# A decoder of sixteen sequences on one core: attention values multiplied ahead, the query product moved into the row-score bank, and the blocks of an iteration put in another order

## The chip, the cores and the metric

The kernel runs on one NeuronCore of a Trainium2 chip. The metric is the device time of one execution in microseconds (us), the median of several. TensorE (PE in the profile, PEld for its weight loads) multiplies matrices into eight PSUM banks; VectorE (DVE), ScalarE (ACT) and GpSimd (POOL) do the elementwise work; SyncE (SP) issues most of the transfers. Each engine takes its instructions strictly in the order in which the program lists them, and waits on semaphores.

## The reference

For each of 16 sequences of 256 tokens by 128 channels (all of f32), in three stages, each added to its input and normalised over the channels:

```python
# 1. state-space layer, per sequence
proj = x @ in_proj_w.T                 # 256 channels and 256 of a gate
u = silu(conv(hs, 4 taps));  dt, Bm, Cm = rms-normalised parts of u @ x_proj_w.T
dt = softplus(dt @ dt_proj_w.T + dt_proj_b)
h = exp(dt * A) * h + dt * u * Bm      # scan over tokens, for 16 states
y = (sum over states of h * Cm + u * D) * silu(gate);  out = y @ out_proj_w.T
# 2. attention of 8 heads of 128 over all keys of the context
...
kh, vh = context @ Wk, context @ Wv
attn = softmax(1.5 * q @ kh.T * 128 ** -0.5)
out = sum over heads of (attn @ vh) @ Wout + bout
# 3. eight experts, the two with the highest sigmoid taken, square(relu(x @ w1)) @ w2
```

The two-sequence shapes of the reference's own parts are fused: the context, 16 rows of 64, is read by every sequence as 1024 keys of 96 channels.

## The kernel before, in words

**Folded weights.** In the prologue `fold` multiplies Wq by Wk and Wv by Wout for each head, so that a head's query is `x1 @ wqk` (96 channels) against the raw context, and its output is `g @ wvo`, where g is the context weighted by the exponentials of the scores.

**One pipeline, written out by hand.** `run_pipeline` calls `iteration(i)` for i from -3 to 17 on every engine. An iteration has eight intervals, h = 0 to 7. It works on five sequences at once: their input projection (jn = i + 3), the front of the state-space layer (jf = i + 2), its scan (js = i + 1), the attention (i), and the experts (jx = i - 1, jo = i - 2). In interval h head g = 8 i + h - 1 is scored and weighed, and head g + 2 is prepared. The order of the blocks within an interval is the order of the lines of each engine's `iteration`; there is no scheduler. SCANS and DECAYS (lines 32 and 34) say which of the 16 states are scanned, and which decays computed, in which interval and in which of its three places.

**Preparing a head.** `queries` (L498 to L500) multiplies x1 by wqk, split into two halves of reduced precision each (names ending in hi and lo), into bank `qz`. ACT copies it to `q_hi` (L734), DVE subtracts to get `q_lo` (L1069). `row_scores` (L438) multiplies q_hi by all 1024 keys for 128 queries at a time into `sm`, two banks wide; DVE takes each row's maximum (`row_max`, L997); the second 128 queries overwrite the first in `sm` and so wait for the first maximum. PE then transposes the maxima (L618) and ACT copies them as a 97th row of q_hi (L823), which subtracts them from the scores.

**Scoring and weighing.** `scores` makes the transposed scores of two heads for 128 keys (three products, L416 to L418) in one of two banks `st`; ACT exponentiates them into `p_t` (L654). `weigh` (L426) sums over the keys, in full f32, the context rows with a column of ones (`ctx_1`, 97 columns, the stationary operand) against `p_t` (512 columns: two heads by 256 queries), in bank `gb`, over eight calls for a pair of heads. ACT copies that sum to `g_t` (L758); PE multiplies it by `wvo` (L582, 129 columns, the last the sum of the exponentials) into `qz`, the same bank as the query's; DVE takes the reciprocal (L1125) and adds the head to `acc` (L1132). The next query waits until that addition is done, and the product with wvo waits until q_lo is taken.

**The rest.** Bank `mf` serves all other products in a fixed order. DVE runs the scans (`scan`, L971), POOL makes their input (L863) and multiplies the state by C (L870), DVE sums over the states (`add_state`, L982). In interval 4 DVE ranks the experts (L1082 to L1157), in interval 0 it convolves (L1035, L1039), in intervals 2 and 6 it takes the moments of the normalisations.

Of the kernel before, what the change touches and what calls it, by code (L numbers as in the profile page):

```python
# [5 lines left out]
F32 = mybir.dt.float32  # L6
# [6 lines left out]
I = 256  # L13
CT = I // 128
N = 16
# [16 lines left out]
SCANS = [(4, None, None), (5, 6, None), (7, 8, 9), (10, 11, 12), (None, None, 13), (14, 15, None), (None, None, 0), (1, 2, 3)]  # L32

DECAYS = [(5, None, None), (6, 7, None), (8, 9, 10), (11, 12, 13), (14, None, None), (15, None, None), (None, 0, 1), (2, 3, 4)]
# [71 lines left out]
def decoder(nc, d, out):  # L106
    with ExitStack() as ctx:
# [6 lines left out]
        def sem(name):  # L114
# [5 lines left out]
        gb = psum("gb", [128, 512])  # L120
        qz = psum("qz", [128, 512])
# [4 lines left out]
        last_outs = [gb, qz, mf, gb]  # L126
# [14 lines left out]
        ctx_t = sb("ctx_t", [CD, KEYS])  # L141
        key_hi = sb("key_hi", [CD + 1, KEYS], F32R)
        key_lo = sb("key_lo", [CD + 1, KEYS], F32R)
        ctx_1 = sb("ctx_1", [128, KT, CD + 1])
        wqk = sb("wqk", [128, HEADS, CD])
        wqk_hi = sb("wqk_hi", [128, HEADS, CD], F32R)
        wqk_lo = sb("wqk_lo", [128, HEADS, CD], F32R)
        wvo = sb("wvo", [CD + 1, HEADS, H + 1])
# [3 lines left out]
        w1 = sb("w1", [128, E * W])  # L152
# [20 lines left out]
        step_s = sb("step_s", [128, CT, L])  # L173
# [9 lines left out]
        y = sb("y", [128, CT, L])  # L183

        res1 = sb("res1", [128, QT, H])
# [18 lines left out]
        g_t = sb("g_t", [CD + 1, 2, L])  # L204
        rden = sb("rden", [128, QT])
        acc = sb("acc", [128, QT, H])
# [10 lines left out]
        tied_earlier = sb("tied_earlier", [128, QT, E, E])  # L217
        ahead = sb("ahead", [128, QT, E, E])
# [6 lines left out]
        relu = sb("relu", [128, 2, L])  # L225
        hid = sb("hid", [128, 2, L])
        acc2 = sb("acc2", [128, QT, H])
        out_tok = sb("out_tok", [128, QT, H])
# [7 lines left out]
        others_loaded = sem("others_loaded")  # L236
        consts_set = sem("consts_set")
        wvo_zeroed = sem("wvo_zeroed")
# [13 lines left out]
        fold_set = sem("fold_set")  # L252
        x_t_loaded = sem("x_t_loaded")
# [53 lines left out]
        g_full = sem("g_full")  # L307
        g_t_ready = sem("g_t_ready")
# [17 lines left out]
            (wv_t[:, :, :], d["wv_t"]), (wo[:, :, :], d["wo"]), (out_w[:, :, :], d["out_w"]), (ctx_1[:, :, 0:CD], d["ctx"]),  # L326
            (bout[:, 0, :], d["bout"].partition_broadcast(128)), (bout[:, 1, :], d["bout"].partition_broadcast(128)),
            (router_w[:, :], d["router_w"]), (earlier[:, :, :, :], d["earlier"].partition_broadcast(128)),
            (w1[:, :], d["w1"]), (w2[:, :, :], d["w2"]),
        ]  # L330
        FRONT, OTHERS = 16 * len(front_loads), 16 * len(other_loads)
        CONSTS = 8
# [51 lines left out]
        def _(pe):  # L384
# [18 lines left out]

            def scores(g, h, c):

                kt, pair = CH * (h % 2) + c, (h // 2) % 2
                if isinstance(g, int) and g == 0 and c == 0:
                    pe.wait_ge(key_lo_set, 1)
                if kt == 0:
                    pe.wait_ge(row_ready, g + 2)  # L410
                    pe.wait_ge(q_lo_ready, g + 2)
# [8 lines left out]
            def weigh(g, h, c, pairs):  # L420
                kt = CH * (h % 2) + c
                pe.wait_ge(p_ready, CH * g + c + 1)
                if kt == 0:
                    if due(pairs):
                        pe.wait_ge(g_t_ready, pairs)
                m = mm(gb[0:CD + 1, :], ctx_1[:, kt, :], p_t[:, kt, :, :].rearrange("p a q -> p (a q)"), start=kt == 0, stop=kt == KT - 1)  # L426
                if kt == KT - 1:
                    m.then_inc(g_full, 1)
# [41 lines left out]
            def last_experts(jx):  # L470
# [8 lines left out]
                pe.wait_ge(g_t_ready, B * HEADS // 2)  # L479
# [10 lines left out]
            def queries(i, g, h, nh):  # L490

                if h == HEADS - 1:
                    pe.wait_ge(mf_drained, use("x1", i + 1))
                if isinstance(g, int) and g < 0:
                    pe.wait_ge(wqk_lo_set, 1)
                if due(past := g - 2):
                    pe.wait_ge(acc_added, past)
                mm(qz[0:CD, 0:L], wqk_hi[:, nh, :], x1_hi[:, :], start=True, stop=False)  # L498
                mm(qz[0:CD, 0:L], wqk_hi[:, nh, :], x1_lo[:, :], start=False, stop=False)
                mm(qz[0:CD, 0:L], wqk_lo[:, nh, :], x1_hi[:, :], start=False, stop=True).then_inc(q_full, 1)  # L500

            def iteration(i):
                jn, jf, js, jx = i + 3, i + 2, i + 1, i - 1
                for h in range(HEADS):
# [4 lines left out]
                    pairs = HEADS // 2 * i + (h - LAG) // 2  # L509
                    if valid_head(g):  # L510
                        scores(g, hd, 0)
                    if valid(js) and h == 7:
                        pe.wait_ge(normed[0], QT * (js + 1))
                        bank_free("x1", js)
                        for qt in range(QT):
                            m = nc.tensor.transpose(mf[:, 128 * qt:128 * qt + 128], x1[:, qt, :], ident[:, :])
                        m.then_inc(mf_full, 1)
                    if valid_head(g - 1):
                        weigh(g - 1, (hd - 1) % HEADS, 2, pairs)
                    if valid_head(g + 2) and h < HEADS - 1:  # L520
                        queries(i, g, h, nh)
                    if valid(jf) and h == 3:
                        pe.wait_ge(xd_sq_ready, jf + 1)
                        bank_free("mean", jf)
                        mm(mf[0:G3, 0:L], group_mean[:, :], xd_sq[:, :], start=True, stop=True).then_inc(mf_full, 1)
                    if valid(jf) and h == 4:
                        pe.wait_ge(xn_ready, jf + 1)
                        bank_free("dt", jf)
                        for ct in range(CT):
                            m = mm(mf[:, L * ct:L * ct + L], dt_w[:, 128 * ct:128 * ct + 128], xn[0:R, :], start=True, stop=True)  # L530
                        m.then_inc(mf_full, 1)
                    if experts and h in (5, 6, 1):
                        shared_hidden(je, HIDDEN_AT[h])
                    if valid_head(g):
                        scores(g, hd, 1)
                    if valid_head(g + 2) and h == HEADS - 1:
                        queries(i, g, h, nh)
                    if valid_head(g + 2) and h < HEADS - 1:
                        row_scores(g + 2, nh, 0)
                    if valid_head(g - 1):  # L540
                        weigh(g - 1, (hd - 1) % HEADS, 3, pairs)
                    if valid_head(g):
                        scores(g, hd, 2)
                    if valid_head(g + 2) and h == HEADS - 1:
                        row_scores(g + 2, nh, 0)
                    if valid_head(g + 2) and h < HEADS - 1:
                        row_scores(g + 2, nh, 1)

                    if valid(jx) and h == 3:
                        pe.wait_ge(normed[1], QT * (jx + 1))  # L550
                        bank_free("x2", jx)
# [700 lines left out]
```

## Time and profile before

| | |
|---|---|
| median of 3 runs | 1585.43 us (1584.96 to 1586.05) |
| the profiled execution, whole | 1584.36 us |
| its span in the trace | 1582.6 us |
| PE busy, of the span | 1351.5 us, 85% |
| DVE busy | 1330.4 us, 84% |
| ACT busy | 932.9 us, 59% |
| POOL busy | 866.0 us, 55% |
| mean granted clock of PE | 0.947 of full speed (2.4 GHz) |

Busy time is the union of an engine's instructions; the matmuls' ends are modelled. What ended a wait is inferred from semaphores.

### The profile page before, as it was taken

Reading aid. Unit: us, or ns where it says so; the run is one execution under the profiler, and the core shown is the slowest. Engines: PE = TensorE matmul, PEld = TensorE weight load, DVE = VectorE, ACT = ScalarE, POOL = GpSimd, SP = SyncE. Lnnn points to the kernel's source line nnn. Section 1 sums busy time; section 2 is a strip of 40 time slices with the busy share of each in tenths; the row PEclk is TensorE's granted clock in tenths of the full one; section 3 lists DMA queues with packets and bytes.
Section 4 is the critical chain, followed back from the end, with each engine's and each line's share of the span. In section 5 each row is a group of like instructions: output and inputs, shape, how many; then the busy total and the mean of one; then the engine's idle time right before and its main releaser. Section 6 shows DMA issues by size and latency. Waiting matters only on the chain.

```text
span 1582.6 us, 19664 instructions
## 1 busy us (share of the span) xinstructions
PE 1351.5 (85%) x5696; PEld 876.9 (55%) x5696; DVE 1330.4 (84%) x2308; ACT 932.9 (59%) x2074; POOL 866.0 (55%) x621
## 2 busy tenths in 40 slices
PE   4148989999898988989898998989899898999996
PEld 3025656555565656556565655646565564656664
DVE  4988898988889898888989888898988889787443
ACT  4446656656566665665666566566656656654443
POOL 3777665655566465556646655664655666463000
PEclk9558999999999999999999999999999999999998
DMA  7031202030210203021120302111030201200000
GB/s 232 4 114 35 80 12 100 4 111 8 81 37 22 93 4 111 7 81 37 36 79 4 111 7 81 37 39 76 4 111 7 81 34 41 75 4 1 4 1 7
DMA packets 33931, 79.75 MB, mean 50 GB/s; under 512 B 4864, under 2 KB 16448, under 8 KB 33824
## 3 DMA queue, kind: packets, MB, share of 16 engines
q1 hardware_dynamic: 33376, 78.29, 14.7%
q8 instruction: 47, 0.77, 0.2%
q14 instruction: 60, 0.49, 0.1%
q10 hardware_dynamic: 448, 0.20, 0.1%
HBM read 75.86 MB, written 2.62 MB: 50 GB/s over the span
## 4 chain that ended last, share of the span: by engine, by line
PE 40%; DVE 32%; issue 15%; ACT 5%; POOL 1%; DVEq 0%; ACTq 0%; POOLq 0%
PE gb L426 13%; DVE hst L971 11%; PE sm L438 5%; DVE ysum L982 5%; DVE mx L997 4%; PE st L416 3%; PE st L417 3%; PE st L418 3%; PE mf L455 3%; DVE acc L1132 2%; DVE vz L1035 2%; PE qz L582 2%; ACT da L662 2%; DVE acc L1023 1%; ACT x L674 1%
## 5 line engine op out<-in xcount | busy, mean ns | idle before, releaser
L870 POOL TENSOR_TENSOR hc<-hst,c_all 128x512 f32<-128x512 f32 x248 | 324.8, 1310 | 453.1 <-DVE hst L971 453.1
L426 PE MATMUL gb<-p_t,ctx 128*97 128x512 f32 x1024 | 538.2, 607 | 0.1
L971 DVE TENSOR_TENSOR_SCAN hst<-da,db 128x512 f32<-128x512 f32 x256 | 392.3, 1533 | 26.0 <-issue 21.7
L863 POOL TENSOR_TENSOR db<-dtu,b_all 128x512 f32<-128x512 f32 x256 | 391.6, 1533 | 1.3
L997 DVE TENSOR_REDUCE mx<-sm 128x1 fp32r<-128x1024 f32 x256 | 311.3, 1216 | 77.3 <-PE sm L438 77.3
L654 ACT ACTIVATE p_t<-st 128x512 f32<-128x512 f32 x512 | 302.0, 590 | 71.2 <-PE st L418 67.6
L416 PE MATMUL st<-q_hi,key_hi 97*128 97x512 f32 x512 | 321.4, 628 | 0.6 <-issue 0.6
L662 ACT ACTIVATE da<-dt,a_neg 128x255 f32<-128x255 f32 x512 | 229.0, 498 | 23.0 <-POOL dt L905 22.7
L438 PE MATMUL sm<-key_hi,q_hi 96*128 96x512 f32 x512 | 180.1, 434 | 51.2 <-DVE mx L997 45.2
L417 PE MATMUL st<-q_lo,key_hi 97*128 97x512 f32 x512 | 204.6, 400 | 0.0
L418 PE MATMUL st<-q_hi,key_lo 97*128 97x512 f32 x512 | 202.8, 396 | 0.0
L426 PEld LDWEIGHTS gb<-p_t,ctx 128*97 128x97 f32 x1024 | 156.4, 168 | 39.2 <-issue 6.2
L982 DVE TENSOR_TENSOR ysum<-ysum,hc 128x512 f32<-128x512 f32 x256 | 172.3, 673 | 0.1
L823 ACT ACTIVATE q_hi<-sm 1x256 fp32r<-1x256 f32 x128 | 48.1, 376 | 184.4 <-PE sm L618 184.1
L416 PEld LDWEIGHTS st<-q_hi,key_hi 97*128 97x128 f32 x512 | 98.3, 192 | 94.6 <-issue 52.3
L438 PEld LDWEIGHTS sm<-key_hi,q_hi 96*128 96x128 f32 x512 | 87.4, 197 | 106.8 <-issue 86.9
L417 PEld LDWEIGHTS st<-q_lo,key_hi 97*128 97x128 f32 x512 | 99.0, 193 | 56.6 <-issue 51.7
L734 ACT ACTIVATE q_hi<-qz 96x256 fp32r<-96x256 f32 x128 | 48.6, 380 | 112.3 <-PE qz L500 111.9
L582 PEld LDWEIGHTS qz<-wvo,g_t 97*128 97x128 f32 x512 | 78.1, 195 | 62.6 <-issue 60.8
L418 PEld LDWEIGHTS st<-q_hi,key_lo 97*128 97x128 f32 x512 | 97.4, 190 | 21.7
L681 ACT ACTIVATE relu<-mf 128x512 f32<-128x512 f32 x60 | 35.9, 598 | 97.9 <-PE mf L447 97.9
L498 PE MATMUL qz<-x_hi,wqk_hi 128*96 128x256 f32 x128 | 60.6, 473 | 34.1 <-DVE acc L1132 33.2
(156 smaller groups left out, 1932.0 us busy)
## 6 DMA issues: line engine op xcount, KB each, us to landing
b_all<-bc_rows SPq DMA_DIRECT2D x64, 512.0 KB, 6.4
c_all<-bc_rows SPq DMA_DIRECT2D x64, 512.0 KB, 7.4
x_t<-in_x_t SPq DMA_DIRECT2D x16, 128.0 KB, 2.0
x_tok<-in_x SPq DMA_DIRECT2D x16, 128.0 KB, 2.1
out<-out_tok SPq DMA_DIRECT2D x16, 128.0 KB, 4.7
w<-in_w SPq DMA_DIRECT2D x2, 512.0 KB, 6.6
p_t<-in_wq_t SPq DMA_DIRECT2D x1, 512.0 KB, 6.3
p_t<-in_wo SPq DMA_DIRECT2D x1, 512.0 KB, 7.7
```

Source lines behind the costliest of these rows:

```text
L416: mm(st[c % 2][:, :], key_hi[:, ks], hi, start=True, stop=False)
L417: mm(st[c % 2][:, :], key_hi[:, ks], lo, start=False, stop=False)
L418: mm(st[c % 2][:, :], key_lo[:, ks], hi, start=False, stop=True).then_inc(st_full, 1)
L426: m = mm(gb[0:CD + 1, :], ctx_1[:, kt, :], p_t[:, kt, :, :].rearrange("p a q -> p (a q)"), start=kt == 0, stop=kt == KT - 1)
L438: m = mm(sm[:, 512 * k:512 * k + 512], q_hi[0:CD, (h // 2) % 2, h % 2, 128 * qt:128 * qt + 128], key_hi[0:CD, 512 * k:512 * k + 512], star ...
L654: fn(p_t[:, CH * (h % 2) + c, :, :], st[c % 2][:, :].rearrange("p (a q) -> p a q", a=2), ACT.Exp).then_inc(p_ready, 1)
L662: m = fn(da[:, n % RING, ct, 1:L], dt[:, ct, 1:L], ACT.Exp, scale=a_neg[:, ct, n:n + 1])
L863: tt(db[:, n % RING], dtu[:, :, :], b_all[:, n:n + 1, :].to_broadcast([128, CT, L]), ALU.mult).then_inc(db_ready, 1)
L870: tt(hc[:, n % RING], hst[:, n % RING], c_all[:, n:n + 1, :].to_broadcast([128, CT, L]), ALU.mult).then_inc(hc_ready, 1)
L971: v.tensor_tensor_scan(rows, decays, drives, 0.0, ALU.mult, ALU.add).then_inc(scan_done, 1)
L982: v.tensor_tensor(ysum[:, :, :], ysum[:, :, :], hc[:, n % RING], ALU.add).then_inc(ysum_done, 1)
L997: v.tensor_reduce(mx[:, qt, CD:CD + 1], sm[:, :], AX.X, ALU.max).then_inc(max_ready, 1)
```

## The change: what it does

1. **Values multiplied ahead.** `values`, for all 1024 keys and 8 heads the context times wvo with a column of ones, is computed once in the prologue (`fold_values`, `copy_values`: a key tile at the end of each interval of iteration -1). `weigh` takes a 128x128 block of `p_t` as the stationary operand and 129 columns of `values` as the moving one, and sums head outputs and denominators directly into two banks `z`, one for each head of a pair. The copy to g_t, the product with wvo and the bank `gb` are gone.
2. **The query in the row-score bank.** `queries` writes to the first 256 columns of `sm`. It now waits for the previous head's maxima to have been copied (`row_ready`), and `row_scores` for q_lo, not q_hi, since it overwrites the query.
3. **Heads added in pairs** in the odd intervals (`add_heads`), where interval 1 and interval 3 on use two halves of `acc`; POOL starts the sum in interval 1, not 3.
4. **Another order of the blocks** in each interval, on PE, ACT and DVE, with state 4 moved from the first to the second place of interval 0 and the decays of states 0 to 4 one place earlier.
5. Memory that is used only in the prologue is reused later, and the experts' first weights are loaded by ACT after the fold, into a part of `p_t`.

```diff
-SCANS = [(4, None, None), (5, 6, None), ...
+SCANS = [(None, 4, None), (5, 6, None), ...
-DECAYS = [..., (None, 0, 1), (2, 3, 4)]
+DECAYS = [..., (0, 1, 2), (3, 4, None)]
...
+            def fold_values(kt):
+                for f in range(2):
+                    if kt:
+                        pe.wait_ge(values_set, 2 * kt - 1 + f)
+                    mm(st[f][:, :], ctx_t[:, 128 * kt:128 * kt + 128], wvo[:, 4 * f:4 * f + 4, :]..., start=True, stop=True).then_inc(values_full, 1)
...
-            def weigh(g, h, c, pairs):
+            def weigh(g, h, c):
                 kt = CH * (h % 2) + c
                 pe.wait_ge(p_ready, CH * g + c + 1)
-                if kt == 0:
-                    if due(pairs):
-                        pe.wait_ge(g_t_ready, pairs)
-                m = mm(gb[0:CD + 1, :], ctx_1[:, kt, :], p_t[:, kt, :, :]..., start=kt == 0, stop=kt == KT - 1)
+                for a in range(2):
+                    if kt == 0 and due(past := g - 1 + a):
+                        pe.wait_ge(acc_added, past)
+                    for qt in range(QT):
+                        m = mm(z[a][:, qt, :], p_t[:, kt, a, 128 * qt:128 * qt + 128], values[:, kt, h - h % 2 + a, :],
+                               start=kt == 0 and qt == 0, stop=kt == KT - 1 and qt == QT - 1)
+                    if kt == KT - 1:
+                        m.then_inc(z_full, 1)
...
             def row_scores(g, h, qt):
-                pe.wait_ge(q_hi_ready, g + 1)
                 if qt == 0:
-                    if due(past := g):
-                        pe.wait_ge(row_ready, past)
+                    pe.wait_ge(q_lo_ready, g + 1)
...
             def queries(i, g, h, nh):
-                if due(past := g - 2):
-                    pe.wait_ge(acc_added, past)
-                mm(qz[0:CD, 0:L], wqk_hi[:, nh, :], x1_hi[:, :], start=True, stop=False)
+                if due(past := g + 2):
+                    pe.wait_ge(row_ready, past)
+                mm(sm[0:CD, 0:L], wqk_hi[:, nh, :], x1_hi[:, :], start=True, stop=False)
...
+                    elif h == 2:
+                        scores_0()
+                        query()
+                        scores_1()
+                        weigh_before_2()
+                        row_scores_0()
+                        weigh_before_3()
+                        scores_2()
+                        row_scores_1()
+                        weigh_0()
+                        scores_3()
+                        channel_projection()
+                        transpose_max()
+                        weigh_0_late_and_1()
+                        values_of_prologue()
...
+                    def add_heads():
+                        if valid_head(g - 2) and hd % 2 == 0:
+                            for a in range(2):
+                                dve.wait_ge(z_full, g - 1 + a)
+                                v.reciprocal(rden[:, a, :], z[a][:, :, H]).then_inc(rden_ready, 1)
...
```

The lists of calls for the other seven intervals, and for ACT and DVE, are written in the same way.

The first place is DVE's queue in interval 4 of a full iteration, from q_lo of the next head to the ranking of the experts (`mx` is a row maximum, `hst` a scan, `prob`, `above`, `tied` the ranking). Before:

```order
L1069 TENSOR_TENSOR q_lo<-qz,q_hi 96x256
L1082 TENSOR_SCALAR den_logit<-ex_logit 128x16
L1084 RECIPROCAL prob<-den_logit 128x16
L1088 TENSOR_TENSOR above<-prob 128x128
L1089 TENSOR_TENSOR tied<-prob 128x128
L997 TENSOR_REDUCE mx<-sm 128x1 x2
L1125 RECIPROCAL rden<-qz 128x2
L1132 SCALAR_TENSOR_TENSOR acc<-qz,rden,acc 128x128 x2
L1142 TENSOR_TENSOR tied_earlier<-tied,earlier 128x128
```

And in the changed kernel:

```order
L1447 TENSOR_TENSOR q_lo<-sm,q_hi 96x256
L1368 TENSOR_REDUCE mx<-sm 128x1
L1467 TENSOR_SCALAR den_logit<-ex_logit 128x16
L1469 RECIPROCAL prob<-den_logit 128x16
L1473 TENSOR_TENSOR above<-prob 128x128
L1474 TENSOR_TENSOR tied<-prob 128x128
L1368 TENSOR_REDUCE mx<-sm 128x1
L1551 TENSOR_TENSOR tied<-tied,earlier 128x128
```

The first maximum stands ahead of the ranking, the second behind its first half, and the addition of the head (two rows) is in the next interval.

The second place is PE's queue in the same interval, from the dt projection to the transposed maxima. Before, with the product with wvo (`qz<-wvo,g_t`) and both halves of the row scores (`sm<-key_hi,q_hi`) ahead of it:

```order
L438 MATMUL sm<-key_hi,q_hi 128x512 x2
L426 MATMUL gb<-p_t,ctx 97x512
L416 MATMUL st<-q_hi,key_hi 128x512
L417 MATMUL st<-q_lo,key_hi 128x512
L418 MATMUL st<-q_hi,key_lo 128x512
L438 MATMUL sm<-key_hi,q_hi 128x512 x2
L445 MATMUL mf<-x_hi,w_hi 128x256
L446 MATMUL mf<-x_lo,w_hi 128x256
L447 MATMUL mf<-x_hi,w_lo 128x256
```

And in the changed kernel, from the query (`sm<-x_hi,wqk_hi` and on) through the weighing to the first half of the row scores:

```order
L507 MATMUL sm<-x_hi,wqk_hi 96x256
L508 MATMUL sm<-x_lo,wqk_hi 96x256
L509 MATMUL sm<-x_hi,wqk_lo 96x256
L550 MATMUL mf<-xn,dt_w 128x256 x2
L424 MATMUL st<-q_hi,key_hi 128x512
L425 MATMUL st<-q_lo,key_hi 128x512
L426 MATMUL st<-q_hi,key_lo 128x512
L436 MATMUL z<-values,p_t 128x129 x4
L448 MATMUL sm<-key_hi,q_hi 128x512 x2
```

A weighing is now four products of 129 columns where it was one of 512, the query and the row scores share `sm`, and a weighing of the head before stands between them.

## Rows read from the trace of the kernel before

**Rows 1.** Busy time by stretch (stretch, length, PE, PEld, DVE, ACT, POOL, clock, DMA).

```profile
637.20:729.30 92.10, 82.24 (x354) 53.42 (x354) 81.80 (x143) 57.56 (x130) 54.36 (x40) 0.98 0.16 51
...
1462.30:1555.00 92.70, 90.26 (x387) 57.83 (x388) 39.91 (x96) 41.80 (x84) 1.46 (x2) 1.00 0.01 2
```

**Rows 2.** Busy time by stretch, intervals 2, 3, 4 and 6, cut at q_lo.

```profile
669.83:681.67 11.84, 9.72 (x39) 5.95 (x38) 11.69 (x25) 8.44 (x23) 8.52 (x6) 1.00 0.00 0
681.67:695.07 13.40, 10.81 (x45) 6.43 (x44) 11.80 (x16) 8.18 (x22) 9.88 (x8) 1.00 0.08 23
695.07:709.62 14.55, 11.99 (x54) 8.38 (x53) 10.97 (x27) 7.26 (x15) 3.50 (x4) 0.88 0.61 199
...
719.57:732.65 13.08, 11.94 (x57) 7.81 (x56) 10.64 (x24) 9.23 (x22) 8.62 (x8) 1.00 0.21 66
```

**Rows 3.** DVE's waits in that iteration (us in total, times, longest).

```profile
DVE mx L997 <- PE sm L438: 4.1, 6, 1.4
DVE rden L1125 <- PE qz L582: 1.7, 1, 1.7
DVE x_lo L1061 <- ACT x_hi L731: 1.7, 1, 1.7
DVE hst L971 <- issue: 1.6, 1, 1.6
```

**Rows 4.** PE in order of time, interval 5 (start, length, [idle before]).

```profile
712.12 1.02 PE L426 MATMUL gb<-p_t,ctx 128*97 128x512 f32 x2
712.98 0.61 PE L582 MATMUL qz<-wvo,g_t 97*128 97x129 f32 x4
713.42 1.06 PE L455 MATMUL mf<-w,hid 128*128 128x128 f32 x8
```

**Rows 5.** DVE and PE in order of time, interval 4.

```profile
698.22 1.21 DVE L997 TENSOR_REDUCE mx<-sm 128x1 fp32r<-128x1024 f32 x1
...
699.58 1.19 PE L438 MATMUL sm<-key_hi,q_hi 96*128 96x512 f32 x2 [2.56 <-DVE mx L997]
...
700.80 1.22 DVE L997 TENSOR_REDUCE mx<-sm 128x1 fp32r<-128x1024 f32 x1 [1.38 <-PE sm L438]
```

**Rows 6.** Busy time by stretch, after that wait one iteration earlier.

```profile
607.50:610.90 3.40, 3.40 (x10) 2.55 (x11) 1.23 (x1) 0.86 (x2) 0.00 (x0) 0.56 1.02 392
```

**Rows 7.** Row scores and a head's addition in order of time, intervals 7, 0.

```profile
643.71 1.22 DVE L997 TENSOR_REDUCE mx<-sm 128x1 fp32r<-128x1024 f32 x1 [0.89 <-PE sm L438]
...
645.42 0.38 ACT L823 ACTIVATE q_hi<-sm 1x256 fp32r<-1x256 f32 x1 [0.98 <-PE sm L618]
...
646.57 0.16 DVE L1125 RECIPROCAL rden<-qz 128x2 f32<-128x2 f32 x1
...
647.29 1.23 DVE L971 TENSOR_TENSOR_SCAN hst<-da,db 128x512 f32<-128x512 f32 x1
```

**Rows 8.** A query and its copy in order of time, interval 1.

```profile
658.24 0.36 PE L498 MATMUL qz<-x_hi,wqk_hi 128*96 128x256 f32 x1 [1.30 <-DVE acc L1132]
...
658.87 0.38 ACT L734 ACTIVATE q_hi<-qz 96x256 fp32r<-96x256 f32 x1 [2.16 <-PE qz L500]
```

**Rows 9.** ACT in order of time, from interval 2 to 3.

```profile
677.96 0.87 ACT L674 ACTIVATE out_tok<-acc,shift,rstd 128x128 f32<-128x128 f32 x2
...
679.21 0.20 ACT L667 ACTIVATE lvar<-mean_var 128x2 f32<-128x2 f32 x1 [0.39 <-DVE mean_var L1005]
...
680.08 0.59 ACT L654 ACTIVATE p_t<-st 128x512 f32<-128x512 f32 x1
```

**Rows 10.** Weight loads by line (busy us, mean ns of one).

```profile
L582 PEld LDWEIGHTS qz<-wvo,g_t 97*128 97x128 f32 x512 | 78.1, 195 | 62.6 <-issue 60.8 <-ACT g_t L758 1.8
```

**Rows 11.** DVE by line, iteration 6 (busy us, mean ns of one).

```profile
L971 DVE TENSOR_TENSOR_SCAN hst<-da,db 128x512 f32<-128x512 f32 x16 | 24.5, 1531 | 1.6 <-issue 1.6
```

**Rows 12.** Busy time by stretch, iteration -1.

```profile
44.00:107.00 63.00, 14.33 (x34) 8.64 (x35) 57.55 (x63) 25.25 (x58) 46.18 (x29) 0.50 0.22 72
```

**Rows 13.** ACT in order of time at the end.

```profile
1553.86 0.58 ACT L758 ACTIVATE g_t<-gb 97x512 f32<-97x512 f32 x1
```

More of the change, by code:

```diff
@@ L518, in iteration @@
[L518 to L551, printed above, removed]
-                        for qt in range(QT):
-                            m = nc.tensor.transpose(mf[:, 128 * qt:128 * qt + 128], x2[:, qt, :], ident[:, :])
-                        m.then_inc(mf_full, 1)
@@ L620, in iteration, with scores_0, transpose_x1 @@
-                    if valid_head(g):
-                        weigh(g, hd, 1, pairs)
+                    def scores_0():
+                        if valid_head(g):
+                            scores(g, hd, 0)
+                    def transpose_x1():
+                        if valid(js) and h == 7:
+                            pe.wait_ge(normed[0], QT * (js + 1))
+                            bank_free("x1", js)
+                            for qt in range(QT):
+                                m = nc.tensor.transpose(mf[:, 128 * qt:128 * qt + 128], x1[:, qt, :], ident[:, :])
+                            m.then_inc(mf_full, 1)
@@ new lines, in first_layer_early, with gate_projection @@
+                    def first_layer_early():
+                        if experts and h == 4:
+                            shared_hidden(je, HIDDEN_AT[h])
+                    def gate_projection():
+                        if valid(jf) and h == 0:
+                            bank_free("gate", jf)
+                            for ct in range(CT):
+                                m = mm(mf[:, L * ct:L * ct + L], in_w[:, I + 128 * ct:I + 128 * ct + 128], x_t[:, :], start=True, stop=True)
+                            m.then_inc(mf_full, 1)
@@ new lines, in router_logits, with second_layer @@
+                    def router_logits():
+                        if valid(jx) and h == 3:
+                            bank_free("router", jx)
+                            for qt in range(QT):
+                                m = mm(mf[:, E * qt:E * qt + E], x2_t[:, 128 * qt:128 * qt + 128], router_w[:, :], start=True, stop=True)
+                            m.then_inc(mf_full, 1)
+                    def second_layer():
+                        if experts and h in OUTS_AT:
+                            shared_outs(je, OUTS_AT[h])
@@ new lines, in input_projection, with scores_3 @@
+                    def input_projection():
+                        if valid(jn) and h == 7:
+                            pe.wait_ge(x_t_loaded, 16 * (jn + 1))
+                            bank_free("hs", jn)
+                            for ct in range(CT):
+                                m = mm(mf[:, L * ct:L * ct + L], in_w[:, 128 * ct:128 * ct + 128], x_t[:, :], start=True, stop=True)
+                            m.then_inc(mf_full, 1)
+                    def scores_3():
+                        if valid_head(g):
+                            scores(g, hd, 3)
```

1120 lines of the change are left out of this document (754 added, 366 removed).

## The prediction

> **What bounds the kernel now.** I read the busy time by stretch first. The x1 transposes repeat at 637.2 and 729.3 us, so a full iteration takes 92.1 us; there are 15 of that kind (i = 0 to 14, the first somewhat shorter), then one without scans, a prologue of some 100 us and a short tail. In a full iteration PE is busy 82.2 us and DVE 81.8; in the one without scans PE is busy 90.3 of 92.7 and DVE 39.9 [rows 1]. So the end of the run belongs to PE, and the fifteen iterations to two engines that are each nearly full and wait for one another in turn.
>
> The intervals show the turns. I cut them where DVE begins q_lo. In interval 2 DVE is busy 11.69 of 11.84 us and PE 9.72; in interval 4 DVE is busy 10.97 of 14.55, in interval 6 10.64 of 13.08 [rows 2]. Since DVE's work does not get less by this change, the period is DVE's busy time and its waits. The waits by engine put names to these: 4.1 us on row scores for a maximum, 1.7 on the product with wvo, 1.7 on x1_hi, 1.6 before a scan: 9.1 us of the 10.3 that DVE does not work [rows 3]. The rest is gaps of some 0.05 us between small instructions.
>
> **The change, part by part.**
>
> *The sums over the values.* A weighing before takes from 712.12 to 712.98, 0.86 us for 2 passes of 512 columns. The product with wvo has just the shape of the new products, 129 columns: 4 passes from 712.98 to 713.42, 0.11 us each [rows 4]. A new weighing has 8 such passes, 0.88 us: +0.02 us, 32 times in an iteration, +0.6 us of PE. The product with wvo goes, 8 x 0.44 = 3.5 us, and 4 copies to g_t of 0.58 us each [rows 13] on ACT, which is busy 57.6 of 92.1 us [rows 1]. PE gets 2.9 us per iteration less. Bounds: at the old 0.86 the gain is 3.5; if each pass waits for its own weight load it is a large loss (a rival below).
>
> *Interval 4.* Here the old order shows its cost. DVE takes the first maximum at 698.22, behind the ranking; PE stands idle 2.56 us for it, then DVE waits 1.38 us for the second scores [rows 5] and 1.74 for the product with wvo, the 1.7 of [rows 3]. One iteration earlier the granted clock over the 3.4 us behind that idle stretch is 0.56, near the lower of its two levels, 1.2 GHz [rows 6], so PE also works at half speed when it is needed. The new order takes the first maximum ahead of the ranking and lets the ranking run while PE makes the second scores. Nothing of the 9.1 us need remain in this interval but a new wait, next.
>
> *The query in the row-score bank.* The wait added is that row scores overwrite the query and so follow q_lo. Where a maximum is DVE's very next instruction, DVE stands still from the end of q_lo to the scores. The nearest row is the turn from the first maximum to the second, 0.89 us with PE at hand [rows 7]. In intervals 0, 4, 6 and 7 the order has the maximum next: 4 x 0.89 = 3.6 us. In 1, 3 and 5 a scan stands between, and in 2 two sets of moments, and these cover it. Behind the waiting row scores on PE are a weighing and the third scores, which PE makes up later in those intervals, as it is the less loaded there.
>
> The other half of the ring is from the second maximum to the next q_lo. From the end of a maximum at 644.93 ACT's copy of the row starts 0.49 us later and takes 0.38 [rows 7]; from the query's start to its copy's start are 0.63 us, and the copy takes 0.38 [rows 8]: 1.9 us, some 2.1 with a semaphore's delay or two. DVE must have that much work behind the second maximum. It has the convolutions in interval 0, a scan and two experts in 1, two scans in 3, ranking, scan and experts in 4, more in 5 and 6. It is short in 2 and 7, with one scan and its sum. In 7 I take 0.4 us of waiting. In 2 ACT has the outputs, 0.87 us, and the moments and squares, from 679.21 to 680.08, another 0.87 [rows 9], ahead of the next exponential and then the copy of the query: DVE would wait 0.4 to 1.3 us, and I take 0.9, the middle.
>
> *Around x1* (intervals 6 and 7) the residual's chain of moments, normalisation, transpose, halves and query stays as long as it was. It costs 1.7 us of waiting before [rows 3]; in the new order three decays stand ahead of the inverse deviation on ACT, and the query then waits for the low half. I take 1.3, between nothing and the 1.7.
>
> *Heads added in pairs.* One head's reciprocal and additions take 0.72 us, from 646.57 to 647.29 [rows 7]; they move between intervals and sum to the same. The wait of 1.7 goes, as a pair's sum is finished behind the first maximum. PE's next pair waits for both additions: in the odd intervals it has scores and the second row scores to do first.
>
> *Sum for one iteration:* 9.1 out, 3.6 + 0.4 + 0.9 + 1.3 = 6.2 in: -2.9 us, a period of 89.2. Fifteen give -43.5. PE's 82.2 less 2.9 stays below that.
>
> *The rest.* The iteration without scans is PE's: -2.9. In the tail a copy of 0.58 us and a product of 0.44 leave the chain behind the last exponentials: -1. The prologue gets 16 products of 512 columns for the values, and 16 copies, at the end of each interval of iteration -1. There PE is busy 14 of 63 us, ACT 25 and DVE 58, at clock 0.50 [rows 12]; at half clock a product is 2 x 0.86 us, so 28 us for PE and some 10 for ACT (0.6 each, like a copy to g_t). Most lies beside DVE's scans. But ACT's decays stand behind copies that wait for PE, the experts' weights are loaded while ACT waits, and the last tile stands before the first head. Between nothing and 12 us I take +5.
>
> In all -43.5 - 2.9 - 1 + 5 = -42.4 on the profiled execution's 1584.36: 1542. The median shown is 1.1 above that execution. I say **1542 us**. With the waits put in at 4.0 (only the four turns and 0.4) and at 8.3 (ring and x1 at their ends, and 0.9 for interval 7), the same sum gives 1509 and 1574.
>
> **The rivals.**
>
> *More is gained, as the waits and the slow scans cover one another.* A scan of 512 columns takes 1.23 us at 647.29 [rows 7], but the 16 of an iteration have a mean of 1.531 [rows 11]: 16 x 0.30 = 4.8 us are stretch. If the new waits let POOL finish first, some of that is not paid. Half of it gives -2.4 x 15 = -36: 1506. For it: POOL is busy 54 of 92 us [rows 1], so much of DVE's work lies beside it. Against: POOL's work stays the same. The Trainium skill, "SBUF — State Buffer", section "Who interferes with whom", says that a VectorE instruction with two inputs in SBUF contends with a GpSimd instruction that reads SBUF, whichever starts first making the other wait; by that rule a scan that waits for its scores anyway lets POOL go first. The lengths of the scans agree with it, though no row shows the cause. 20%.
>
> *The ring takes it all back.* One turn of the bank is 2.1 us to q_lo, 0.4 for it, 0.89, 1.2, 0.89, 1.2: some 6.7 us, and 1.4 more with two heads' additions between the maxima. Of 11.1 us that leaves 3 to 4.4 for three engines to come to their part late, each behind pieces of 0.86 (a weighing) to 1.8 us (a scan and its sum) that it cannot break off. From 2.9 / 8 = 0.36 us more per interval the gain is gone. At 0.8 more, half a piece, the period is 95.6: 1542 + 96 = 1638. For it: DVE and ACT already wait 0.89 and 0.98 us for this bank with less in it [rows 7]. Against: the order places them just so that something covers each. 12%.
>
> *Nothing much.* The waits move to other places and come to nearly 9 again: 1575 to 1590. 10%, of which 4 within the measurement.
>
> *Each pass waits for its weights.* A weight load of 128 columns takes 195 ns [rows 10], more than the 107 that 129 columns need twice over at full clock. If loads did not overlap, a weighing would take 8 x 0.195 = 1.56 us: +22 us per iteration, and PE's 82.2 would come to 101: 1584 + 15 x 9 + 19 + 5 = 1743. But the product with wvo makes 4 passes in 0.44 us with those same loads [rows 4], so they overlap, and the experts' eight behind it too. The Trainium skill, "TensorE: Matmul & The Clock Gate", section "Back-to-back issue gap", speaks against the change: in a stream of loads and products it gives about 81 ns for 128 columns and about 131 for 512, so four small ones would cost 2.5 times one large one. By that ratio a weighing would take 2.1 us; by the rows 0.88. The rows are of full precision and of this kernel, and I hold to them. 3%.
>
> **How the numbers follow.** The forecast, 1509 to 1574, has 55%; the rivals 20, 12, 10 and 3. From 1490 to 1592 leaves out a fifth: the best of the first rival, most of the ring and all of the last. About 0.2%, 3 us, is what a measurement can tell from no change. Faster: 55 + 20 + 6 = 81%; within it 4%; slower 15%.
>
> **What would show it.** An iteration of 88 to 91 us; DVE busy as before with some 6 to 7 us of waits, four of them for row scores near 0.9; no idle PE of 2.5 us in interval 4 and a clock near 1 there; weighings of eight passes 0.86 to 0.90 us apart. I am wrong if a maximum or q_lo waits over a microsecond in most intervals, if the passes are near 0.2 us, or if scans take much less than 1.5 in the mean.

## The result, and the profile after

The changed kernel takes 1488.6 us in the median (1486.3 to 1491.6, 4 runs) where the kernel before takes 1585.7 beside it: a ratio of 0.9385, 95% interval 0.9363 to 0.9406. It is faster by 97 us. The forecast of 1542 had 43 of these, and its range ended at 1490, 1.4 us above the measured time.

Where the time came from is read at the x1 transposes, of which there are 32: kernel after, PE on that tile, durations (ns, least/median/most) and first and last start.

```profile
L528 PE MATMUL mf<-ident,x x32: 270/273/335, 100.1 to 1376.3; 128*128 128x128 f32 x32
```

Before, they start from 98.9 to 1462.5. So the prologue is 1.2 us longer, the fifteen full iterations take 1276.2 us where they took 1363.6 (-87.4), and from the last transpose to the end of the span it is 113.5 us in place of 120.1 (-6.6). Together that is the -92.8 of the two spans, 1489.8 against 1582.6.

Engines' busy time of the whole span after:

```profile
PE 1313.1 (88%) x8288; PEld 1116.1 (75%) x8288; DVE 1278.2 (86%) x2306; ACT 896.6 (60%) x2026; POOL 840.0 (56%) x621
```

This row holds the miss. DVE's busy time fell by 52.2 us, from 1330.4, with 2306 instructions where it had 2308. What the span has beyond DVE's busy time fell from 252.2 to 211.6, by 40.6. The forecast was 0 and 42.4. The two add up to the span by definition; what busy time is worth in time is for the experiments.

Busy time by stretch, kernel after: one full iteration from q_lo to q_lo, then its interval 3 and the interval 4 behind it (columns as in [rows 1]).

```profile
579.99:665.22 85.23, 78.56 (x516) 67.68 (x515) 78.16 (x144) 54.83 (x125) 52.54 (x40) 1.00 0.14 55
654.41:665.22 10.81, 10.26 (x66) 8.62 (x66) 10.28 (x16) 7.20 (x19) 8.71 (x7) 1.00 0.12 47
...
665.22:675.55 10.33, 9.56 (x66) 8.31 (x65) 8.25 (x23) 6.87 (x14) 4.64 (x5) 1.00 0.70 261
```

Against [rows 1] this iteration is 6.9 us shorter, DVE 3.6 us less busy and PE 3.7. Interval 4 went from 14.55 to 10.33 us, at clock 1.00 where it had 0.88, and interval 3 from 13.40 to 10.81 [rows 2]. DVE's waits in the iteration, after (total, times, longest):

```profile
DVE mx L1368 <- PE sm L448: 4.5, 5, 1.6
DVE q_lo L1447 <- ACT q_hi L933: 0.8, 1, 0.8
DVE shift L1382 <- ACT rstd L860: 0.3, 1, 0.3
DVE wqk_then_y L1517 <- PE mf L614: 0.2, 1, 0.2
```

That is 5.8 us where [rows 3] had 9.1 and the forecast 6.2. The waits came out nearly as worked out. The rest is in how long DVE's instructions took. By line over the whole run, first before, then after (busy us, mean ns):

```profile
L971 DVE TENSOR_TENSOR_SCAN hst<-da,db 128x512 f32<-128x512 f32 x256 | 392.3, 1533 | 26.0 <-issue 21.7 <-POOL db L863 4.1
...
L1039 DVE SCALAR_TENSOR_TENSOR vz<-hs,chan,vz 128x256 f32<-128x256 f32 x96 | 55.6, 635 | 0.0
...
L1035 DVE TENSOR_SCALAR vz<-hs,chan 128x256 f32<-128x256 f32 x32 | 33.4, 1083 | 1.1 <-ACT hs L848 1.1
...
L1089 DVE TENSOR_TENSOR tied<-prob 128x128 f32<-128x128 f32 x16 | 18.3, 1146 | 0.0
...
L1088 DVE TENSOR_TENSOR above<-prob 128x128 f32<-128x128 f32 x16 | 15.0, 941 | 0.6
...
L1066 DVE SCALAR_TENSOR_TENSOR gs<-vz,gs 128x512 f32<-128x512 f32 x16 | 11.6, 728 | 0.0
```

```profile
L1342 DVE TENSOR_TENSOR_SCAN hst<-da,db 128x512 f32<-128x512 f32 x256 | 381.0, 1489 | 4.8 <-POOL db L1235 4.2 <-issue 0.6
...
L1410 DVE SCALAR_TENSOR_TENSOR vz<-hs,chan,vz 128x256 f32<-128x256 f32 x96 | 40.3, 483 | 0.0
L1406 DVE TENSOR_SCALAR vz<-hs,chan 128x256 f32<-128x256 f32 x32 | 28.5, 930 | 2.6 <-ACT hs L1100 2.6
L1442 DVE SCALAR_TENSOR_TENSOR gs<-vz,gs 128x512 f32<-128x512 f32 x16 | 26.8, 1676 | 0.0
...
L1473 DVE TENSOR_TENSOR above<-prob 128x128 f32<-128x128 f32 x16 | 4.7, 292 | 0.6
...
L1474 DVE TENSOR_TENSOR tied<-prob 128x128 f32<-128x128 f32 x16 | 4.6, 284 | 0.0
```

The two compares of the ranking (`above`, `tied`) took 33 us before and 9 after, the convolutions (`vz`) 89 and 69, the scans 392 and 381; `gs`, a step of the gate, went the other way, from 11.6 us to 26.8.

Why one instruction takes 0.15 us here and 1.03 there is seen beside POOL. Kernel after, DVE and then POOL in order of time, first a shift of interval 2 with POOL idle, then intervals 6 and 7:

```profile
645.40 0.15 DVE L1382 SCALAR_TENSOR_TENSOR shift<-mean_var,rstd 128x2 f32<-128x2 f32 x1
...
694.11 1.03 DVE L1382 SCALAR_TENSOR_TENSOR shift<-mean_var,rstd 128x2 f32<-128x2 f32 x1 [0.34 <-ACT rstd L860]
...
697.67 1.68 DVE L1442 SCALAR_TENSOR_TENSOR gs<-vz,gs 128x512 f32<-128x512 f32 x1
...
704.22 0.67 DVE L1353 TENSOR_TENSOR ysum<-ysum,hc 128x512 f32<-128x512 f32 x1
704.80 1.21 DVE L1368 TENSOR_REDUCE mx<-sm 128x1 fp32r<-128x1024 f32 x1
705.93 2.04 DVE L1342 TENSOR_TENSOR_SCAN hst<-da,db 128x512 f32<-128x512 f32 x1
```

```profile
693.85 1.27 POOL L1242 TENSOR_TENSOR hc<-hst,c_all 128x512 f32<-128x512 f32 x1 [1.52 <-DVE hst L1342]
...
697.51 1.29 POOL L1242 TENSOR_TENSOR hc<-hst,c_all 128x512 f32<-128x512 f32 x1 [1.16 <-DVE hst L1342]
698.76 1.73 POOL L1235 TENSOR_TENSOR db<-dtu,b_all 128x512 f32<-128x512 f32 x1
...
704.37 1.27 POOL L1242 TENSOR_TENSOR hc<-hst,c_all 128x512 f32<-128x512 f32 x1 [3.88 <-DVE hst L1342]
705.60 1.29 POOL L1235 TENSOR_TENSOR db<-dtu,b_all 128x512 f32<-128x512 f32 x1
```

The shift, on two columns, ends at 695.14, 0.02 us after POOL's product (695.12). gs starts 0.16 us after the start of a product that ends at 698.80, and ends 0.55 us after that end. The scan starts at 705.93 beside a product that ends at 706.89, and ends 1.08 us after that end. Without POOL in the way the three take 0.15, 0.72 and 1.22 us, so each ends about its own length, less 0.13 to 0.17 us, after POOL's product. The sum ysum and the maximum, which read PSUM, keep their 0.67 and 1.21 us beside POOL's product. So in these rows a DVE instruction with its operands in SBUF stood until POOL's running instruction was over. POOL stands in the same way: its product at 698.76, begun while gs was running, takes 1.73 us where the others take 1.27 to 1.29. The Trainium skill, "SBUF — State Buffer", section "Who interferes with whom", gives this rule: with two SBUF inputs on DVE and reads by GpSimd, whoever issues first holds the shared port for the whole instruction. The rows agree.

The passes of the new weighing, kernel after, PE in order of time:

```profile
574.11 1.95 PE L436 MATMUL z<-values,p_t 128*128 128x129 f32 x16
575.81 0.39 PE L664 MATMUL sm<-ident_r,mx 128*97 128x128 f32 x2
```

Sixteen passes from 574.11 to 575.81 are 0.106 us each and 0.85 a weighing, against 0.88 forecast and 0.86 before [rows 4]. Four small passes cost what one large one did. The ratio of 2.5, worked out from the Trainium skill, "TensorE: Matmul & The Clock Gate", section "Back-to-back issue gap", which the prediction cited, doesn't hold for these rows.

### The profile page after: what moved, and what is told of

The parts are those of the page before. It is cut to its first block, busy times and chain, and to the rows that moved or that the text cites. A ratio compares the mean times of both kernels' runs of the same rounds, so it can differ in the third digit from the quotient of the medians.

```text
span 1489.8 us, 24400 instructions
## 1 busy us (share of the span) xinstructions
PE 1313.1 (88%) x8288; PEld 1116.1 (75%) x8288; DVE 1278.2 (86%) x2306; ACT 896.6 (60%) x2026; POOL 840.0 (56%) x621
## 3 DMA queue, kind: packets, MB, share of 16 engines
q8 instruction: 66, 1.08, 0.3%
## 4 chain that ended last, share of the span: by engine, by line
PE 42%; DVE 21%; ACT 17%; issue 11%; POOL 2%; DVEq 0%; ACTq 0%; POOLq 0%
PE z L436 15%; DVE hst L1342 5%; PE st L424 5%; ACT da L853 5%; PE st L425 4%; PE st L426 4%; DVE mx L1368 4%; PE sm L448 3%; ACT p_t L845 3%; DVE ctx_then_acc L1394 2%; DVE ysum L1353 2%; POOL db L1235 2%; DVE vz L1410 2%; DVE vz L1406 2%; PE mf L465 1%
## 5 line engine op out<-in xcount | busy, mean ns | idle before, releaser
L436 PEld LDWEIGHTS z<-values,p_t 128*128 128x128 f32 x4096 | 523.5, 193 | 28.3 <-ACT p_t L845 0.5
L436 PE MATMUL z<-values,p_t 128*128 128x129 f32 x4096 | 538.7, 277 | 0.0
L1235 POOL TENSOR_TENSOR db<-dtu,b_all 128x512 f32<-128x512 f32 x256 | 397.5, 1556 | 1.3
L1342 DVE TENSOR_TENSOR_SCAN hst<-da,db 128x512 f32<-128x512 f32 x256 | 381.0, 1489 | 4.8 <-POOL db L1235 4.2
L1368 DVE TENSOR_REDUCE mx<-sm 128x1 fp32r<-128x1024 f32 x256 | 311.2, 1216 | 84.7 <-PE sm L448 82.0
L845 ACT ACTIVATE p_t<-st 128x512 f32<-128x512 f32 x512 | 294.2, 589 | 132.1 <-PE st L426 131.6
L424 PE MATMUL st<-q_hi,key_hi 97*128 97x512 f32 x512 | 237.5, 464 | 14.9 <-ACT q_hi L1063 13.1
L853 ACT ACTIVATE da<-dt,a_neg 128x255 f32<-128x255 f32 x512 | 222.5, 498 | 9.6 <-POOL dt L1280 9.6
L933 ACT ACTIVATE q_hi<-sm 96x256 fp32r<-96x256 f32 x128 | 48.6, 379 | 114.6 <-PE sm L509 113.2
L1447 DVE TENSOR_TENSOR q_lo<-sm,q_hi 96x256 fp32r<-96x256 f32 x128 | 52.7, 411 | 44.5 <-ACT q_hi L933 44.3
L872 ACT ACTIVATE wvo_then_layers<-mf 128x512 f32<-128x512 f32 x60 | 35.6, 594 | 84.9 <-PE mf L457 84.9
L1505 DVE SCALAR_TENSOR_TENSOR ctx_then_acc<-z,rden,ctx_then_acc 128x128 f32<-128x128 f32 x256 | 78.0, 346 | 6.6
```

The costliest lines, as they stand in the source:

```text
L424: mm(st[c % 2][:, :], key_hi[:, ks], hi, start=True, stop=False)
L436: m = mm(z[a][:, qt, :], p_t[:, kt, a, 128 * qt:128 * qt + 128], values[:, kt, h - h % 2 + a, :], start=kt == 0 and qt == 0, stop=kt == KT ...
L845: fn(p_t[:, CH * (h % 2) + c, :, :], st[c % 2][:, :].rearrange("p (a q) -> p a q", a=2), ACT.Exp).then_inc(p_ready, 1)
L853: m = fn(da[:, n % RING, ct, 1:L], dt[:, ct, 1:L], ACT.Exp, scale=a_neg[:, ct, n:n + 1])
L1235: tt(db[:, n % RING], dtu[:, :, :], b_all[:, n:n + 1, :].to_broadcast([128, CT, L]), ALU.mult).then_inc(db_ready, 1)
L1342: v.tensor_tensor_scan(rows, decays, drives, 0.0, ALU.mult, ALU.add).then_inc(scan_done, 1)
```

## The experiments

Theory S: beyond the waits, the gain is time in which DVE stood behind POOL. Theory O: the order carries the gain. Theory P: PE's shorter work and the free banks carry it.

**The old order, whole and by engine.** Four kernels keep the changed kernel's values, banks and pairs, and call the blocks of every interval in the order of the kernel before, on all three engines (old_all) or on one; the scans' places go with DVE's order and the decays' with ACT's. On DVE:

```diff
-                    if h == 0:
-                        low_query()
-                        row_max_0()
...
+                    low_x1()
+                    scan_a_of_next()
+                    gate_log()
+                    low_query()
...
```

> The changed kernel (values folded, query in the row-score bank, heads in pairs) with the order of the kernel before in every interval on PE, ACT and DVE, scans and decays placed as before. Theory O (the order on DVE frees its instructions from POOL's work and removes the turns): the parts alone give little, 1560 to 1610 us; DVE busy back at about 1330 us, the two compares of the ranking back at 0.9 to 1.1 us each. Theory P (PE has less to do and the banks are free: the parts give it, the order hardly matters): 1485 to 1515 us.

> The changed kernel with only DVE's order as before (PE and ACT as changed). Theory O: most of what the old order costs in all is DVE's part, within 20 us of the kernel with the old order on all engines, 1550 to 1610 us, DVE busy near 1330 us. Theory P: within 15 us of the changed kernel's 1489.

> The changed kernel with PE's order alone as before (ACT and DVE as changed). If the order on DVE is what counts (theory O): 1490 to 1530 us. If PE's order carries the row scores past the weighings (theory P): 1540 to 1600 us, with waits for row scores over 1.5 us in several intervals.

> The changed kernel with ACT's order and decays alone as before (PE and DVE as changed). PE's old order costs 161 us and DVE's 95; on ACT the copy of the query then stands behind the first exponential in every interval. If the ring through the row-score bank is what an order keeps short, each microsecond on ACT counts like one on PE: 1530 to 1600 us. If ACT has slack (busy 55 of 85 us): 1489 to 1510 us.

| order as before on | median, us | ratio to before (95%) | DVE busy, us | compares, mean ns |
|---|---|---|---|---|
| all three | 1678.3 | 1.0564 (1.0524 to 1.0604) | 1302.8 | 706, 349 |
| PE | 1649.9 | 1.0404 (1.0388 to 1.0419) | 1257.0 | 292, 284 |
| DVE | 1584.1 | 0.9989 (0.9979 to 0.9998) | 1316.0 | 939, 1231 |
| ACT | 1526.9 | 0.9631 (0.9616 to 0.9645) | 1252.9 | 292, 284 |

Theory P falls. Theory O falls where it names DVE: PE's order costs more than DVE's, and DVE's alone, though in its range, is 94 us from all three and not within 20. ACT's lies 3 us below the range of the ring. Values and banks in the old order lose 92 us against the kernel before, more than the 52 of the rival in which the ring takes it back. The old order on PE, DVE or ACT alone costs 161, 95 and 38 us against the changed kernel, all three together 190. That they don't add up fits a ring through the row-score bank that is long when any one engine comes late; no run takes this apart. With PE's old order DVE stands before q_lo, kernel old_pe by line:

```profile
L1350 DVE TENSOR_TENSOR q_lo<-sm,q_hi 96x256 fp32r<-96x256 f32 x128 | 53.7, 419 | 211.2 <-ACT q_hi L836 210.6
```

That wait is 44.5 us in the changed kernel. ACT's copy of the query, which it waits for, itself waits 293.5 us for PE's query product there, against 113.2. Here DVE's busy time is lower than in the changed kernel and the run 161 us longer, so a small busy time by itself is no gain. Which of PE's moved blocks carries the 161 us was not tried. DVE's old order alone brings 38 of the 52 us of DVE's busy time back, 25 of them in the compares; with all three old orders 25 come back. The convolutions take 68 to 71 us in all four runs, against 89 before. So with PE and ACT as changed the order on DVE decides the compares, but not the convolutions; no run shows which part of the change shortened those.

**One block moved, in either kernel.**

In the kernel before, interval 4 on DVE, the first maximum goes ahead of the ranking:

```diff
+                        row_max(g + 2, 0)
                         v.tensor_scalar(den_logit[:, :, :], ex_logit[:, :, :], 1.0, None, ALU.add).then_inc(route, 1)
...
                         v.tensor_tensor(tied[:, :, :, :], other, own, ALU.is_equal).then_inc(route, 1)
-                        row_max(g + 2, 0)
```

> The kernel before with one edit: in interval 4 DVE takes the first maximum ahead of the ranking. Theory O: the two compares fall from about 1.0 us to 0.3 each (1.5 to 1.8 us an iteration) and PE's idle 2.56 us with DVE's wait of 1.4 us behind it goes: 3 to 4 us an iteration, 1520 to 1540 us. Theory P: 1575 to 1586 us, as the product with wvo and the two banks still set the turns.

Measured 1540.6 us, ratio 0.9707 (0.9693 to 0.9722): 45.6 us from one moved block, 0.6 us above theory O's range and far from theory P's. The compares fell to 0.67 and 0.35 us, not to 0.3. By line in this kernel:

```profile
L1127 DVE RECIPROCAL rden<-qz 128x2 f32<-128x2 f32 x128 | 20.1, 157 | 21.6 <-PE qz L582 21.2
...
L1090 DVE TENSOR_TENSOR above<-prob 128x128 f32<-128x128 f32 x16 | 10.7, 669 | 0.6
...
L1091 DVE TENSOR_TENSOR tied<-prob 128x128 f32<-128x128 f32 x16 | 5.6, 349 | 0.0
```

The compares are 17.0 us shorter (33.3 before). The wait for the product with wvo is 20.1 us shorter (41.7 before), the one for row scores 8.8 (68.5 after 77.3): 45.9 in all, where the two profiled spans differ by 43.6. The prediction's step for interval 4 had the waits, and not the compares.

The reverse edit in the changed kernel puts the ranking ahead of the maximum:

```diff
                         low_query()
-                        row_max_0()
                         probabilities()
+                        row_max_0()
```

> The changed kernel with one edit: in interval 4 DVE makes the ranking's probabilities and compares ahead of the first maximum, as before the change. Theory O: compares back at 0.9 to 1.1 us, the maximum late by 2.5 us or more: +2 to +4 us an iteration, 1520 to 1550 us. Theory P: 1489 to 1500 us.

Measured 1490.0 us, ratio 0.9402 (0.938 to 0.9425), which can't be told from the changed kernel. Theory O's forecast falls, though the compares are long again; theory P's 1489 to 1500 holds here. DVE and POOL in order of time, kernel rank_first_after, interval 4:

```profile
663.64 1.03 DVE L1473 TENSOR_TENSOR above<-prob 128x128 f32<-128x128 f32 x1
664.59 1.36 DVE L1474 TENSOR_TENSOR tied<-prob 128x128 f32<-128x128 f32 x1
665.88 1.21 DVE L1368 TENSOR_REDUCE mx<-sm 128x1 fp32r<-128x1024 f32 x1
```

```profile
663.25 1.27 POOL L1242 TENSOR_TENSOR hc<-hst,c_all 128x512 f32<-128x512 f32 x1
664.49 1.33 POOL L1235 TENSOR_TENSOR db<-dtu,b_all 128x512 f32<-128x512 f32 x1
```

Each compare ends 0.13 to 0.15 us behind a product of POOL's, so they stand behind POOL again. But in the changed kernel DVE waits in this place for its row scores anyway, 1.60 us of the 4.5 above, and the long compares fill that wait: the total wait for row scores falls from 84.7 to 72.6 us, and DVE's shifts meet less of POOL (13.4 us, 24.6 in the changed kernel). Here, then, time behind POOL cost nothing, because DVE would have waited for something else.

**POOL taken out of the way.** Both kernels with POOL's products of the scan on 32 of 256 columns, so that seven eighths of the states' sums are left out.

```diff
-  tt(db[:, n % RING], dtu[:, :, :], b_all[:, n:n + 1, :].to_broadcast([128, CT, L]), ALU.mult)
+  tt(db[:, n % RING, :, 0:32], dtu[:, :, 0:32], b_all[:, n:n + 1, 0:32].to_broadcast([128, CT, 32]), ALU.mult)
...
```

> The changed kernel with POOL's products of the scan (db and hc) over 32 of 256 columns; the rest of both stays zero, so 7/8 of the states' sums are left out. DVE's instructions are the same. Theory S (the 3.6 us an iteration that DVE's work got shorter beyond my forecast is time in which an instruction with two operands in SBUF stood behind POOL's): scans 1.22 us in the mean, DVE busy near 1190 us, and the kernel 1400 to 1450 us as DVE bounds it. Theory P (PE's turns bound it): scans as short, but 1470 to 1490 us, DVE's waits growing by what its work loses.

> The kernel before with the same cut of POOL's products (32 of 256 columns, the rest zero). Theory S: without POOL in the way the two kernels differ by the waits alone, so this one is 35 to 60 us above the changed kernel with the same cut, its two compares at 0.29 us. Theory P: the difference stays near 97 us.

Measured 1438.2 us (0.9065, 0.9043 to 0.9087) and 1468.5 us (0.9257, 0.9241 to 0.9272). The scans by line, first in the changed kernel, then in the kernel before, both with short products:

```profile
L1347 DVE TENSOR_TENSOR_SCAN hst<-da,db 128x512 f32<-128x512 f32 x256 | 311.2, 1216 | 3.2 <-POOL db L1240 3.2
```

```profile
L976 DVE TENSOR_TENSOR_SCAN hst<-da,db 128x512 f32<-128x512 f32 x256 | 312.9, 1222 | 16.5 <-issue 12.1 <-POOL db L868 3.2 <-ACT da L664 1.1
```

The stretch of the scans is gone, and the compares take 0.29 us in both. DVE's busy time is 1157.1 and 1169.2 us, 12 apart where they were 52: so 40 of the 52 us were time behind POOL's products of the scan, and 12 were not. DVE's busy time falls by 121 us in the changed kernel and by 161 in the kernel before, the time by 50 and 118: busy time taken away is not gained one for one, and the gain also holds waits for POOL's results (the idle time before the scans in the kernel before fell from 26.0 to 16.5 us). The difference of 97 us shrinks to 30, a little below what theory S expected, and not the 97 of theory P. PE is busy 1299.5 and 1327.4 us here, 91% in both, and that difference is 28. PE's share of the chain that ended last is 54% and 69%, where it is 42% and 40% with POOL's products whole. So PE bounds these two runs more than DVE does, and the 30 is not a clean measure of the waits.

**POOL's products cut in two**, the same sums in instructions of half the length.

```diff
-  tt(db[:, n % RING], dtu[:, :, :], b_all[:, n:n + 1, :].to_broadcast([128, CT, L]), ALU.mult).then_inc(db_ready, 1)
+  for ct in range(CT):
+      m = tt(db[:, n % RING, ct, :], dtu[:, ct, :], b_all[:, n, :], ALU.mult)
+  m.then_inc(db_ready, 1)
...
```

> The kernel before with each of POOL's products of the scan (db and hc) issued as two instructions of 256 columns in place of one of 512: the same sums. If a DVE instruction with two operands in SBUF stands until POOL's running instruction is over (theory S), it now stands half as long: scans 1.35 to 1.40 us in the mean (1.53 before), the compares 0.5 to 0.7 us, 1510 to 1555 us. If the stretch is a sharing of bandwidth, or POOL's second half goes first, the scans stay at 1.5 and the time within 10 us of 1585, or above it by POOL's extra instructions.

> The changed kernel with the same split of POOL's products. Theory S: scans 1.35 to 1.40 us (1.49 in the changed kernel), gs near 1.2 (1.68); since the time fell by only 50 us without any of that work, half of the stretch gives at most 25 us: 1465 to 1485 us. Otherwise 1485 to 1510 us.

Measured 1543.6 us (0.9732, 0.9715 to 0.9748) and 1470.9 us (0.9293, 0.9249 to 0.9338), by lines of split_after:

```profile
L1346 DVE TENSOR_TENSOR_SCAN hst<-da,db 128x512 f32<-128x512 f32 x256 | 351.8, 1374 | 14.8 <-issue 8.1 <-POOL db L1236 5.6 <-ACT da L853 0.8
```

```profile
L1236 POOL TENSOR_TENSOR db<-dtu,b_all 128x256 f32<-128x256 f32 x512 | 436.4, 874 | 1.3
```

POOL works longer, 994 us against 840, and yet both kernels gain: 43 us before, 18 after. The scans are at 1.37 us (1.40 in split_before), about halfway between 1.49 and the 1.22 without POOL. A wait for the end of a running instruction explains that: POOL's total time beside DVE grew, and each piece that DVE can stand behind is shorter. The rival, a sharing of bandwidth, had the scans stay at 1.5 us, and falls.

**The waits filled.** In intervals 0 and 4 (and 6, with the state before last) the sum of the state before goes between q_lo and the first maximum; in 4 the ranking's first two instructions follow it, and on ACT the inverse deviation of interval 6 moves ahead of the last exponential.

```diff
                         low_query()
+                        late_state()
                         row_max_0()
...
                         exp_2()
+                        inverse_std_0()
                         exp_3()
-                        inverse_std_0()
```

> The changed kernel with DVE's waits for row scores filled: the sum of the state before goes from the end of intervals 3, 5 and 7 to between q_lo and the first maximum of 4, 6 and 0, in interval 4 also the ranking's first two instructions; on ACT in interval 6 the inverse deviation goes ahead of the last exponential, so that DVE's shift is through before POOL's product. If DVE's chain sets the period: 1.1 + 0.7 + 1.3 + 0.5 = 3.6 us an iteration at most, 1435 to 1465 us. If PE or the bank's turn sets it, the waits come back as q_lo's: 1475 to 1495 us.

Measured 1487.9 us, ratio 0.9381 (0.9367 to 0.9395): no difference from the changed kernel that can be told. Kernel after, PE in order of time in interval 4, behind a q_lo that ends at 665.63:

```profile
665.43 0.39 PE L426 MATMUL st<-q_hi,key_lo 97*128 97x512 f32 x1
665.66 1.06 PE L436 MATMUL z<-values,p_t 128*128 128x129 f32 x8
666.47 0.71 PE L448 MATMUL sm<-key_hi,q_hi 96*128 96x512 f32 x2
```

PE doesn't idle ahead of these row scores; they stand behind a score product and a weighing. So in this place DVE was waiting for PE's own work, and a DVE that is ready sooner gains nothing. For interval 6 that isn't shown: there, in the same trace, PE begins the row scores at 686.80, 0.05 us after q_lo ends. The time is in the second branch's range, but the waits did not come back as q_lo's (45.5 us against 44.5 in the changed kernel); those for row scores are 76.4 against 84.7.

> The split together with the filled waits. If DVE and PE bound the changed kernel in turn, so that neither edit alone shows, the two together give more than their sum: 1440 to 1470 us. If PE's row scores set the period, 1475 to 1490 us, like the better of the two.

Measured 1465.1 us, ratio 0.924 (0.9226 to 0.9254). It is the fastest version, 6 us below split_after, though the intervals of the two touch (0.9249 and 0.9254), so the filling's own part is not settled. The time lies in the first branch's range; whether the two edits give more than their sum is open with it.

## Why the prediction missed, step by step

The step that failed is "Since DVE's work does not get less by this change, the period is DVE's busy time and its waits". It kept DVE's busy time fixed, and that time fell by 52 us. It contains standing behind POOL's products of the scan, by the runs with short products 161 of 1330 us in the kernel before and 121 of 1278 in the changed one: 40 of the 52. Of the other 12, 5 are the reciprocals (20.0 and 14.9 us in all), now two in a row; the rest is spread over small pieces. [Rows 11] had the sign of it, scans of 1.53 in the mean against 1.23 for one alone [rows 7]. The compares, 0.94 and 1.15 us in the lines above, have as many columns as the addition that follows them in the ranking, which takes 0.29. The sum moved the ranking and kept its length.

- The waits: forecast 42.4 us in all by the sum, 40.6 measured outside DVE's busy time, in part by luck, as the terms were off both ways. In the iteration 5.8 us are there in place of 6.2. Three of the four waits at 0.89 are 0.82 or 0.83; that in interval 4 is 1.6, as the row scores stand behind a weighing on PE. Interval 7's 0.4 did not appear, interval 2's 0.9 is 0.81 before the q_lo of interval 3, and 1.3 around x1 is 0.3 to 0.5. A wait of 0.43 before the second maximum of interval 3 was not in the sum.
- The weighing: right, 0.85 for 0.88.
- The prologue: +1.2 for +5. The rest of the end: -6.6 for -3.9.
- The rival of slow scans, at 1506, had the cause and mostly the wrong instructions. Scans gave 11 of the 52 us; the compares gave 24 and the convolutions 20, gs took 15 back, and smaller lines gave the rest.
- The ring rival is real, and the order decides it: 1678 us with the old order.

One term went out without a reason. The 1.6 before a scan [rows 3] is among the 9.1 that the sum takes out, and the prediction does not say why it should go. It did go: over the run such waits were 21.7 us before and are 0.6 after. Kernel before, POOL and then DVE in order of time, interval 3:

```profile
686.04 0.73 POOL L882 TENSOR_TENSOR acc<-x,bout 128x256 f32<-128x256 f32 x1 [3.52 <-ACT x L674]
686.73 1.27 POOL L863 TENSOR_TENSOR db<-dtu,b_all 128x512 f32<-128x512 f32 x1
```

```profile
688.08 2.24 DVE L971 TENSOR_TENSOR_SCAN hst<-da,db 128x512 f32<-128x512 f32 x1 [1.56 <-issue]
```

The scan begins 0.08 us after its input db ends (688.00), and db stood behind the start of the heads' sum, for which POOL waited 3.52 us. The change has two halves of `acc` and starts that sum in interval 1, and POOL's waits there fall from 101.9 us over the run to 9.3.

## What to carry to other kernels

Busy time of VectorE beside GpSimd is not all work: compare an instruction's length with the shortest of its form before it is kept fixed in a sum. Shorter instructions on the engine that the other stands behind can pay even if their total grows, as they did here in both kernels. And a wait that an engine spends on another's unfinished work is no gain to fill, as the filled waits showed in interval 4.

## What was not expected of the hardware

POOL's products db, cut in two, took 874 ns in the mean for 256 columns where 512 took 1556 in the changed kernel, so two cost 0.19 us more than one, POOL's own standing behind DVE included, and the kernel still gained 18 us. The first tap of the convolution, with one tensor operand in SBUF, stood too: 930 ns in the changed kernel and 405 with POOL's products short.
